# Attention scores over all 128 rows, with two zero-padded copies of the queries, in a fused attention and expert layer

## The diff under test

Each query tile is held twice: one copy has the first head's 64 rows and zeros below, the other zeros above and the second head's 64 rows. Both score matmuls now take all 128 rows of `kt` (both heads' keys) as weights and one of the two copies as the moving operand; the zero rows remove the other head. `tile_position` is gone. VectorE's move of a query chunk out of PSUM becomes two operations of 64 partitions, and the zeros are written once per buffer: for the first before the first layer norm, for the second just ahead of the attention. The on-chip arena grows by 4096 bytes per partition.

```diff
@@ -238,7 +238,7 @@
         slot_row = sb("slot_row", NBK, I32)
 
 
-        arena = en(nc.sbuf_tensor("arena", [128, 201024], U8))
+        arena = en(nc.sbuf_tensor("arena", [128, 205120], U8))
         abase = nc.lookup_mls(arena).memorylocations[0].addr
 
         def at(name, n, dt, off):
@@ -247,7 +247,8 @@
 
         kt = [at("kt0", S, BF16, 82240), at("kt1", S, BF16, 0)]
         vx = [at("vx0", KC * 130, BF16, 98624), at("vx1", KC * 130, BF16, 16384)]
-        qt_ = [at("qt0", Q, BF16, 115264), at("qt1", Q, BF16, 33024)]
+        qt_ = [[at("qt0", Q, BF16, 115264), at("qt0h", Q, BF16, 168448)],
+               [at("qt1", Q, BF16, 33024), at("qt1h", Q, BF16, 201024)]]
         pt = at("pt", 4 * 1024, BF16, 37120)
         cx = at("cx", 2 * 520, F32, 45312)
         ctxb = at("ctxb", TQ * D, BF16, 49472)
@@ -770,9 +771,8 @@
                         E.wait_ge(v_q, OCH)
                 for hh in range(2):
                     o = (g % 2) * 1024 + hh * 512
-                    mm = E.matmul(psA[:, o:o + 512], kt[p % 2][hh * 64:hh * 64 + 64, kc * 128:(kc + 1) * 128],
-                                  qt_[p % 2][hh * 64:hh * 64 + 64, qb * 512:(qb + 1) * 512],
-                                  start=True, stop=True, tile_position=(hh * 64, 0))
+                    mm = E.matmul(psA[:, o:o + 512], kt[p % 2][:, kc * 128:(kc + 1) * 128],
+                                  qt_[p % 2][hh][:, qb * 512:(qb + 1) * 512], start=True, stop=True)
                 mm.then_inc(t_s, 1)
 
             def times_v(g):
@@ -1029,16 +1029,27 @@
                 E.tensor_scalar(out=kt[p % 2][:, c * 512:(c + 1) * 512], in0=psK[:], scalar1=bkr[:, p:p + 1],
                                 scalar2=None, op0=ALU.add).then_inc(v_k, 1)
 
+            def move_q(p, c, ps):
+
+                for hh in range(2):
+                    rows = slice(hh * 64, hh * 64 + 64)
+                    op = E.tensor_scalar(out=qt_[p % 2][hh][rows, c * 512:(c + 1) * 512], in0=ps[rows, :],
+                                         scalar1=bqr[rows, p:p + 1], scalar2=None, op0=ALU.add)
+                return op
+
+            def zero_q(i):
+
+                E.memset(qt_[i][0][64:128, :], 0.0)
+                E.memset(qt_[i][1][0:64, :], 0.0)
+
             def evacuate_q(m):
                 p, c = m // NCH, ORDER[m // NCH][m % NCH]
                 E.wait_ge(t_k, gen_a(m, 1) + 1)
-                E.tensor_scalar(out=qt_[p % 2][:, c * 512:(c + 1) * 512], in0=psK[:], scalar1=bqr[:, p:p + 1],
-                                scalar2=None, op0=ALU.add).then_inc(v_k, 1)
+                move_q(p, c, psK[:]).then_inc(v_k, 1)
 
             def evacuate_first_q(c):
                 E.wait_ge(t_q, c + 1)
-                E.tensor_scalar(out=qt_[0][:, c * 512:(c + 1) * 512], in0=psB[:, 512:1024], scalar1=bqr[:, 0:1],
-                                scalar2=None, op0=ALU.add).then_inc(v_q, 1)
+                move_q(0, c, psB[:, 512:1024]).then_inc(v_q, 1)
 
             def evacuate_v(m):
                 p, c = m // NCH, ORDER[m // NCH][m % NCH]
@@ -1221,6 +1232,7 @@
             E.memset(constv[:, 2:3], -0.5).then_inc(v_cst, 1)
             E.memset(zero[:], 0).then_inc(v_cst, 1)
             E.memset(vx[0][:].rearrange("p (k o) -> p k o", o=65)[:, :, 64:65], 1.0)
+            zero_q(0)
             n_ro = 0
             for c in range(NCH + 3):
                 for t in range(4):
@@ -1256,6 +1268,7 @@
 
             E.wait_ge(a_nm, NT)
             E.memset(vx[1][:].rearrange("p (k o) -> p k o", o=65)[:, :, 64:65], 1.0)
+            zero_q(1)
 
             def finish_block(n):
```

## The computation

```python
xn = layernorm(x)                                   # x: [2, 8192, 1024] float32
q = einsum('bsd,dhk->bshk', xn, Wq) + bq            # 16 heads of 64; k and v alike
scores = einsum('bqhk,bshk->bhqs', q, k) / 8.0
ctx = einsum('bhqs,bshk->bqhk', softmax(scores), v)
y = xn + einsum('bqhk,hkd->bqd', ctx, Wo) + bo
attn = layernorm(y) * gamma + beta
# router: softmax(xn @ gate_w), top 2 of 8 experts, weights normalised
# each expert: silu(gate) * up (2048 wide), then down to 1024
out = x + attn + moe(xn)
```

## Baseline

| | |
|---|---|
| median of 3 runs | 3052.91 us (3050.77 to 3052.95) |
| the profiled execution | 3057.53 us; span of its slowest core 3056.0 us |
| TensorE matmuls busy | 2877.9 us, 94% of the span |
| ScalarE busy | 2174.8 us, 71% |
| VectorE busy | 620.2 us, 20% |
| granted TensorE clock, 300 to 2000 us (inside the attention) | 1.00 |
| score matmuls (L773) busy, share of the chain that ended last | 801.6 us, 19% |
| probability-times-value matmuls (L791) | 860.8 us, 20% |
| exponentials (L967) | 1903.7 us, 8% |

### Its profile

How to read it: one execution, slowest core, us unless ns; L and a number is a source line. 1 busy time by engine, 2 the same in 40 slices (tenths; PEclk the granted TensorE clock), 3 DMA queues, 4 the chain that set the end, 5 groups by cost and what they waited for, 6 DMA issues and landing times.

```text
span 3056.0 us, 90957 instructions; the slowest of 8 cores (3020.0 to 3056.0 us)
## 1 busy us (share of the span) xinstructions
PE 2877.9 (94%) x38146; PEld 1808.6 (59%) x38146; DVE 620.2 (20%) x1078; ACT 2174.8 (71%) x2418; POOL 505.3 (17%) x561
## 2 busy tenths in 40 slices
PE   5689999999999999999999999899999999999998
PEld 3455555555555555555555555444677887877786
DVE  6731111111111111111111111155511111111111
ACT  6789999999999999999999999999311111111111
POOL 1000001010101011001000000022533333333332
PEclk9789999999999999999999999999999999999999
DMA  9863417657666666675665572321476466367730
GB/s 275 293 208 132 148 47 164 150 125 153 153 148 146 144 168 132 137 163 122 148 143 121 128 152 81 125 77 71 132 197 165 94 171 197 66 164 205 197 44 3
DMA packets 136391, 434.83 MB, mean 142 GB/s; under 512 B 77056, under 2 KB 77264, under 8 KB 103744
## 3 DMA queue, kind: packets, MB, share of 16 engines
q0 software_dynamic: 67888, 264.64, 37.7%
q1 hardware_dynamic: 68112, 164.38, 18.3%
HBM read 852.55 MB, written 169.66 MB: 334 GB/s over the span
## 4 chain that ended last, share of the span: by engine, by line
PE 78%; ACT 9%; DMA 7%; issue 3%; DVE 2%; POOL 1%; SPq 0%; POOLq 0%; another core or an unknown queue 0%; DVEq 0%; ACTq 0%
PE psB L791 20%; PE psA L773 19%; PE psA L887 15%; ACT pt L967 8%; PE psK L695 6%; PE psV L703 6%; DMA ringu<-wsc,widx 5%; PE psB L920 4%; DMA xst<-x 2%; PE psK L920 2%; PE psV L920 2%; PE psK L699 2%; PE psK L852 1%; PE psV L852 0%; ACT xnTs L948 0%
## 5 line engine op out<-in xcount | busy, mean ns | idle before, releaser
L967 ACT ACTIVATE pt<-psA 128x1024 bf16<-128x1024 f32 x2048 | 1903.7, 1051 | 52.1 <-PE psA L773 43.1
L791 PEld LDWEIGHTS psB<-vx,pt 128*128 128x128 bf16 x16384 | 613.3, 97 | 490.9 <-issue 490.7
L791 PE MATMUL psB<-vx,pt 128*128 128x65 bf16 x16384 | 860.8, 195 | 23.1 <-DVE cx L1266 13.1
L773 PE MATMUL psA<-qt,kt 64*128 64x512 bf16 x4096 | 801.6, 387 | 28.4 <-ACT pt L967 27.9
L887 PE MATMUL psA<-xtb,ringu 128*128 128x128 bf16 x9984 | 584.0, 221 | 31.5 <-DMA ringu<-wsc,widx 31.3
L887 PEld LDWEIGHTS psA<-xtb,ringu 128*128 128x128 bf16 x9984 | 575.7, 99 | 50.0 <-issue 34.1
L773 PEld LDWEIGHTS psA<-qt,kt 64*128 64x128 bf16 x4096 | 202.1, 92 | 429.1 <-issue 342.9
L988 ACT ACTIVATE silb<-psA 128x512 f32<-128x512 f32 x156 | 93.1, 597 | 498.3 <-PE psA L887 498.3
L695 PE MATMUL psK<-xnTs,wqkv 128*128 128x512 bf16 x1024 | 372.1, 397 | 14.1 <-DVE kt L1029 8.5
L703 PE MATMUL psV<-wqkv,xnTs 128*128 128x128 bf16 x4096 | 366.3, 219 | 3.0 <-issue 3.0
L703 PEld LDWEIGHTS psV<-wqkv,xnTs 128*128 128x128 bf16 x4096 | 247.1, 98 | 7.4 <-issue 3.8
(11 more groups left out here) (171 smaller groups left out, 1229.3 us busy)
## 6 DMA issues: line engine op xcount, KB each, us to landing
xnTs<-xnT SPq DMA_DIRECT2D x91, 1024.0 KB, 7.4
wsc<-gate_up POOLq DMA_DIRECT2D x64, 1024.0 KB, 8.8
xst<-x SPq DMA_DIRECT2D x64, 512.0 KB, 14.5
wsc<-down POOLq DMA_DIRECT2D x32, 1024.0 KB, 9.5
xnT<-xnTs SPq DMA_DIRECT2D x16, 1024.0 KB, 10.3
xs<-zero POOLq DMA_DIRECT2D x13, 792.0 KB, 4.5
xre<-x SPq DMA_DIRECT2D x16, 512.0 KB, 3.3
out<-outst POOLq DMA_DIRECT2D x16, 512.0 KB, 3.3
```

Of the source, the lines that this page charges most:

```text
L773: mm = E.matmul(psA[:, o:o + 512], kt[p % 2][hh * 64:hh * 64 + 64, kc * 128:(kc + 1) * 128], qt_[p % 2][hh * 64:hh * 64 + 64, qb * 512:(qb ...
L791: mm = E.matmul(psB[:, hh * 512 + j * 65:hh * 512 + j * 65 + 65], pt[:, po:po + 128], vx[p % 2][:, vo:vo + 65], start=(kc == 0 and j == 0) ...
L967: E.activation(pt[:, (g % 4) * 1024:(g % 4 + 1) * 1024], psA[:, (g % 2) * 1024:(g % 2 + 1) * 1024], AF.Exp, bias=EXP_BIAS, scale=0.125).th ...
```

## On the chip

Slower: a run takes 1.3% more time than it did.

The kernel after took 3086.17, 3093.62 and 3099.31 us, against 3052.93 us before (median of four, 3050.77 to 3069.92); the ratio is 1.0134, 95% interval 1.0088 to 1.018, some 41 us. A fourth run took 3393.57 us with a granted clock of 0.85 on one die; it and all runs of this kind, of either kernel, are left out of every comparison here. The profiled execution took 3093.62 us, its slowest core (core 0) 3092.1 us.

The account below looks back on a forecast made before the run. The prediction took TensorE to bound the 2048 attention steps: -0.008 us a step, -16 us, plus 3 us, against some 3053 us before, gave 3040 us, with a range of 2990 to 3100 us.

Parts of the forecast that it names:

- two pauses at the changes between half and full height: In each attention step on TensorE, around the score pair: some 0.20 us of pauses, both removed by the change.
- Its rival: Attention steps: pauses are waits for ScalarE's semaphore and stay; near 3458 us, or 3240 if only one; no separate chance given.
- the price of the serial pair: Score matmuls of an attention step, two times 512 columns in series: 0.43 us at 2.4 GHz, 0.46 at a unit's price.
- the forecast 0.87 to 0.92 us: TensorE's new attention step, values, unit and scores, against 0.89 us before: -40 to +60 us over 2048 steps.
- the gain of 0.008 us a step: Net saving taken for each of the 2048 attention steps, -16 us in all.
- TensorE sets the pace: In the 2048 attention steps TensorE was taken to rule, so a step's change counts 2048 times.
- the list of waits: Profile sign from the attention: score matmuls waited only 25.0 us for ScalarE in 1700 us, read as TensorE ruling.
- caps the gain: In the attention, ScalarE hardly waits for its turn now, so it limits what the change can save; no size given.
- the slow side of its estimate: Attention step of 0.92 us against 0.89: +0.03 us, times 2048, +60 us.
- The zeros and the second operation per query chunk: On mostly idle VectorE: zeros about 2 us for each of four writes, some hidden; 3 us added to the forecast.

## Review

### Why the prediction was wrong

**The main cause.** A step of the attention is, on TensorE, two score matmuls of 512 columns, eight value matmuls of 65 columns and as a rule one projection unit of 512 columns; on ScalarE it is one exponential of the 128x1024 scores. The change makes the two score matmuls serial, so their results are ready 0.22 us later: from their first weight load to the exponential it takes 0.495 us before and 0.719 us after at the least (the lowest twentieth of the steps). The scores have two PSUM buffers, so this delay lies in a loop: the scores of step g wait for exponential g-2, and exponential g waits for them. After, the medians are 1.020 us of exponential, 0.114 us to TensorE and 0.723 us to exponential g, 1.857 us for two steps. That is 0.928 us a step, where ahead of the change ScalarE ran back to back at 0.903 us (0.907 in the mean). Some 1500 ordinary steps (under 1 us from one exponential to the next) lose 0.021 us each, 32 us of the 37 net that the attention lost; the whole kernel lost about 41. With the second head's score matmul cut to 260 of 512 columns, and so the loop by 0.105 us, the ordinary step took 0.912 us and the kernel 3034.42 us. With as much work taken out of the projections instead, the step stayed at 0.928 us. With 0.11 us of value matmuls moved ahead of the scores, and no work added, the kernel took 3221.81 us.

**Right: two pauses at the changes between half and full height.** The score matmuls before contract over 64 rows (half height), all others over 128. The prediction read about 0.20 us of pauses a step out of the starts of the weight loads, one at each change of height, and said that they would go. They did: scores, values and one unit take 0.43+0.24+0.22 = 0.89 us in the chain of the kernel after, 0.32+0.35+0.22 = 0.89 us before. Its rival, pauses that belong to the wait for ScalarE's semaphore, would have kept them, and would have given 3240 to 3458 us. The Trainium skill's page "TensorEngine Tiling (Array Packing)", section "Key Properties", says that a change of tiling mode drains TensorE; this case's traces agree as far as they go, with a pause of 0.11 us at a change.

**Right: the price of the serial pair.** 0.43 us, or 0.46 at a unit's price, was foreseen for two times 512 columns; 0.43 us was measured. The step of TensorE's work lies in the forecast 0.87 to 0.92 us, but the gain of 0.008 us a step that was assumed does not show: it is 0.89 us in both kernels.

**Wrong: "TensorE sets the pace".** This step failed, and with it the multiplication of a change of TensorE's time by 2048. The prediction took the list of waits, 25.0 us for ScalarE in 1700 us, as proof that TensorE ruled. With half of the projections left out of the kernel before, 0.11 us less TensorE work in a step, its ordinary step stayed at 0.910 us. ScalarE set it, with TensorE at 0.89 us close behind. The list could not show it: a matmul's record reaches 0.17 us beyond its columns (0.38 us for 0.215), and a wait shorter than that vanishes under it. In the kernel after, 88% of the ordinary steps (mean of the cores, some 1340 on each) begin their scores within 1 ns of 0.114 us after an exponential's end, a plain wait, and the list counts 39. The Trainium skill's page "Perfetto Trace Analysis", section "Tensor Engine Instruction (MATMUL, LD_WEIGHTS)", says that the profiler estimates where a matmul ends and does not observe it; these traces fit that, as 64 matmuls of 512 columns of the kernel before, all of one line of its expert stage, have 379 ns each. What did show the pace were ScalarE's records: 1045 ns in the median before, up to 1197, most of them begun 0.10 to 0.18 us ahead of their predecessor's end. Where its work comes late, in the kernel after, the records keep their bare length of 1018 to 1025 ns.

**Missing: latency as a cost of its own.** This is the term that would have given the loss; with ScalarE named as the pace and nothing else, the forecast would have been no change. The prediction weighed what engines are busy with, 0.43 us against 0.32 plus two pauses. Before, the two heads' scores were computed side by side, and the pause behind them fell on TensorE alone, outside the path to the exponential. The change trades that pause for a matmul inside the path. TensorE's sum is the same, and the scores are ready 0.22 us later. ScalarE "caps the gain" in the prediction, but its sum had no term for a step longer than the work of both engines, 0.89 and 0.903 us. The measured time lies between the 2990 and 3100 us that it gave, but by luck: the slow side of its estimate, 60 us more, came from 0.92 us of TensorE work in a step, and TensorE had 0.89.

**Not foreseen: the steps with two projection units.** They cost TensorE 1.12 us in both kernels. Before, the slack hid part of it and their period was 1.043 us; after, 1.123 us: 18 us for 228 of them. On the other side stalls over 1.3 us fell from 56 to 42 a core, net 17 us; no run isolated why.

**Right, and small: VectorE.** The first exponential starts at 194.8 us in the mean of the cores, 196.2 before. The zeros and the second operation per query chunk cost nothing that shows.

### What to carry to other kernels

Where two engines hand work back and forth through two buffers, write down the loop (engine 1's record, hand-over, time until engine 2's result is complete, hand-over) beside both engines' sums of work; the step is the largest of the three, with the loop halved (here 0.89, 0.903 and 0.928 us after the change). Two matmuls side by side can be worth more there than TensorE's sum says, as here, where both results were ready 0.22 us sooner although TensorE paused afterwards. Ask which engine sets the pace with the distances between starts and with records that stretch beyond their bare length, not with a list of waits in which short waits can hide.

### What was not expected of the hardware

ScalarE begins the next exponential of 128x1024 before the record of the last has ended: a record alone lasts 1018 to 1023 ns, yet in the kernel before they follow each other every 903 to 904 ns, and records there grow to 1197 ns, where exponentials begin early and are held by the one ahead. In the kernel after, none of core 0 between 300 and 2000 us is longer than 1025 ns.

Four more value matmuls of 65 columns a step, 107377 instructions in place of 90993, came with 38 stalls of 35.4 us in all ahead of the value matmuls, called "issue" in the waits of core 0, against 5 stalls of 7.4 us. That they come from fetching instructions is only a guess from the counts; it was not isolated.
